# Attention values normalised in place in their PSUM bank, and split from there right behind the normalisation

### What does this kernel compute?

```python
def _lora_linear(x, W, A, B):
    return x @ W + SCALING * (x @ A @ B)
...
q = _lora_linear(hidden_states, Wq, Aq, Bq).reshape(bsz, q_len, NH, HD)
k = _lora_linear(traces, Wk, Ak, Bk).reshape(bsz, t_len, NKV, HD)
v = _lora_linear(traces, Wv, Av, Bv).reshape(bsz, t_len, NKV, HD)
...
scores = jnp.einsum('bhqd,bhtd->bhqt', q, k) / jnp.sqrt(jnp.asarray(HD, q.dtype))
attn = jax.nn.softmax(scores, axis=-1)
context = jnp.einsum('bhqt,bhtd->bhqd', attn, v)
...
out = _lora_linear(context, Wo, Ao, Bo)
return hidden_states + out
```

### What was edited?

The SBUF tile `attn` goes. Norm writes its result back over the pv values in PV_BANK, and at_hi and at_lo read it there. The first pv step of the next unit overwrites the bank, so it now waits for at_lo of the unit before, where it waited for norm. The windows of at_hi and at_lo of units 0, 1 and 2 move. By ORDER this makes, in each engine's own list: ScalarE's at_hi of unit 0 from behind exponential 9 of unit 1 to ahead of it; at_hi of unit 1 from behind exponential 4 of unit 2 (numbers from 0) to behind its exponential 2; at_hi of unit 2 from behind exponential 11 of unit 3 to behind its exponential 8. VectorE's at_lo of unit 0 goes from behind the last maximum of unit 3 to behind its maximum 4; at_lo of unit 1 keeps its place; at_lo of unit 2 goes behind the residual addition that followed it. TensorE's and GpSimd's lists and all of unit 3's places stay.

```diff
-    "at_hi": [(57.36, 76.71), (85.79, 108.05), (150.03, 185.27), (177.03, 205.43)],
-    "at_lo": [(51.62, 91.80), (94.72, 108.41), (113.76, 131.40), (155.56, 178.78)],
+    "at_hi": [(64.40, 66.71), (91.95, 92.40), (126.70, 126.80), (177.03, 205.43)],
+    "at_lo": [(66.00, 66.80), (92.72, 93.41), (127.30, 127.40), (191.56, 192.78)],
...
-        attn, a2 = place("attn", [P, 2, QH], F32, a2)
...
                 if c == 0:
                     pe.wait_ge(v_set, (TC * (b + 1) + 1) // 2)
                     if u:
-                        pe.wait_ge(attn_set, u)
+                        pe.wait_ge(at_lo_set, u)
...
                     act.activation(at_hi[:, h * RH:(h + 1) * RH, b, :],
-                                   attn[:, u % 2, :].rearrange("p (r q) -> p r q", r=RH), ACT.Copy
+                                   ps[:, PV_BANK, 0:QH].rearrange("p (r q) -> p r q", r=RH), ACT.Copy
                                    ).then_inc(at_hi_set, 1)
...
-                    dve.tensor_tensor(attn[:, u % 2, :], ps[:, PV_BANK, 0:QH], inv[:, :], ALU.mult
+                    dve.tensor_tensor(ps[:, PV_BANK, 0:QH], ps[:, PV_BANK, 0:QH], inv[:, :], ALU.mult
                                       ).then_inc(attn_set, 1)
...
-                    dve.tensor_tensor(at_lo[:, heads, b, :], attn[:, u % 2, :].rearrange("p (r q) -> p r q", r=RH),
+                    dve.tensor_tensor(at_lo[:, heads, b, :], ps[:, PV_BANK, 0:QH].rearrange("p (r q) -> p r q", r=RH),
                                       at_hi[:, heads, b, :], ALU.subtract).then_inc(at_lo_set, 1)
```

### What did one profiled run look like?

One profiled execution on the slowest core, in us unless ns is written; L12 is line 12 of the kernel. 1 busy time (PEld: TensorE's weight loads), 2 busy tenths in 40 slices (PEclk: granted clock), 3 DMA queues, 4 the chain that ended last, 5 costly groups with the idle time before them and its releaser, 6 DMA issues.

```text
span 149.8 us, 3057 instructions; the slowest of 8 cores (145.7 to 149.8 us)
## 1 busy us (share of the span) xinstructions
PE 138.5 (92%) x868; PEld 109.9 (73%) x868; DVE 90.8 (61%) x115; ACT 75.7 (51%) x141; POOL 68.1 (45%) x62
## 2 busy tenths in 40 slices
PE   4989999995999999949999999989999999999991
PEld 4889999984999999949998854523567365547870
DVE  0265646549993005664797779886799954757012
ACT  3376569956938120200855787642778574401000
POOL 3042411595544970000003868899669996700000
PEclk9999888999998889996899999977999999999999
DMA  2889999999729987970265929998000000022012
GB/s 77 236 263 267 284 345 287 334 287 285 230 54 196 195 167 182 190 155 15 49 144 122 279 35 266 279 296 215 7 0 4 0 0 0 0 66 61 0 59 64
DMA packets 13630, 22.46 MB, mean 150 GB/s; under 512 B 1816, under 2 KB 9208, under 8 KB 13616
## 3 DMA queue, kind: packets, MB, share of 16 engines
q1 hardware_dynamic: 13328, 22.02, 55.8%
q10 hardware_dynamic: 288, 0.26, 0.5%
HBM read 16.24 MB, written 0.92 MB: 115 GB/s over the span
## 4 chain that ended last, share of the span: by engine, by line
PE 64%; SPq 11%; DVE 6%; DMA 6%; issue 5%; POOL 4%; ACT 1%; DVEq 0%; ACTq 0%
PE ps L512 12%; PE ps L514 12%; PE ps L513 12%; PE ps L608 7%; PE ps L661 7%; PE ps L648 6%; SPq L419 6%; SPq L410 4%; POOL prob_sum L504 4%; DMA wq_raw<-wq 3%; PE ps L680 3%; DMA k_stack<-k_stage_lo 3%; DVE wkv_lo L882 2%; DVE wkv_raw L877 2%; DVE q_stage_lo L911 1%
## 5 line engine op out<-in xcount | busy, mean ns | idle before, releaser
L951 DVE TENSOR_REDUCE maxima<-ps 112x2 f32<-112x750 f32 x32 | 29.3, 937 | 21.1 <-PE ps L608 20.8
L498 POOL TENSOR_TENSOR prob_sum<-probs 125x448 f32<-125x448 f32 x16 | 20.4, 1295 | 28.9 <-ACT probs L854 27.4
L854 ACT ACTIVATE probs<-ps 125x448 f32<-125x448 f32 x48 | 25.0, 542 | 14.1 <-PE ps L648 13.8
L608 PE MATMUL ps<-k_stack,q_stack 96*112 96x376 f32 x64 | 17.8, 360 | 2.8 <-DMA k_stack<-k_stage_lo 1.9
L480 POOL TENSOR_TENSOR ctx_lo<-ctx_raw,ctx_hi 128x376 fp32r<-128x376 f32 (+1 forms) x16 | 16.0, 1032 | 8.5 <-ACT ctx_hi L779 8.3
L512 PE MATMUL ps<-x_hi,wq_hi 128*128 128x224 f32 x64 | 18.7, 292 | 0.5 <-DVE wq_lo L905 0.5
L513 PE MATMUL ps<-x_lo,wq_hi 128*128 128x224 f32 x64 | 18.6, 291 | 0.0
L514 PE MATMUL ps<-x_hi,wq_lo 128*128 128x224 f32 x64 | 18.6, 291 | 0.0
L648 PE MATMUL ps<-q_stack,k_stack 97*125 97x448 f32 x48 | 17.8, 394 | 0.6 <-ACT probs L854 0.5
L905 DVE TENSOR_TENSOR wq_lo<-wq_raw,wq_hi 128x512 fp32r<-128x512 f32 (+1 forms) x17 | 11.6, 685 | 8.6 <-ACT wq_hi L769 8.4
L958 DVE RECIPROCAL inverse<-ps 128x112 f32<-128x112 f32 x16 | 12.1, 814 | 6.9 <-PE ps L680 6.9
(11 more groups left out here) (87 smaller groups left out, 289.9 us busy)
## 6 DMA issues: line engine op xcount, KB each, us to landing
wo_raw<-wo SPq DMA_DIRECT2D x8, 512.0 KB, 7.4
wq_raw<-wq SPq DMA_DIRECT2D x15, 256.0 KB, 7.9
wkv_raw<-wkv SPq DMA_DIRECT2D x8, 256.0 KB, 8.9
q_stack<-q_stage_hi SPq DMA_DIRECT2D x8, 224.0 KB, 3.4
ctx_raw<-ctx_t SPq DMA_DIRECT2D x8, 188.0 KB, 8.8
ctx_raw<-ctx_t SPq DMA_DIRECT2D x8, 187.0 KB, 8.7
x_raw<-x_t SPq DMA_DIRECT2D x8, 112.0 KB, 7.4
q_stack<-q_stage_lo SPq DMA_DIRECT2D x4, 224.0 KB, 3.8
```

The costliest lines, as they stand in the source:

```text
L498: pool.tensor_tensor(prob_sum[:, j, :], probs[:, first % SLOTS, j, :], probs[:, (first + 1) % SLOTS, j, :], ALU.add).then_inc(sum_half, 1)
L608: mm = pe.matmul(ps[0:NQ, NAT_BANKS[n % 2][e], 0:NTE], qst[0:STK, h * JH + j, r, b, :], kst[0:STK, h * JH + j, cols], start=True, stop=True)
L854: act.activation(probs[:, n % SLOTS, j, :], ps[0:TR, S_BANKS[(NS * u + i) % 2], 0:QH], ACT.Exp, scale=SM).then_inc(exp_done, 1)
L951: dve.tensor_reduce(maxima[:, u % 2, 2 * i:2 * i + 2], ps[0:NQ, bank:bank + 2, off:off + NT], AX.X, ALU.max).then_inc(max_done, 1)
```

### How fast was the old version?

| what | value |
|---|---|
| time, median of 3 | 151.78 us (151.24 to 153.47) |
| the profiled execution's own time | 151.72 us |
| its span, slowest core | 149.8 us (all cores 145.7 to 149.8) |
| busy TensorE matmul | 138.5 us, 92% |
| busy VectorE / ScalarE / GpSimd | 90.8 / 75.7 / 68.1 us |
| share of TensorE in the chain that ended last | 64% |
| the page's largest share behind it | 11% DMA-issuing queue |

### What did the forecast say?

From 95 us on TensorE, nearly always busy, was taken to set the pace. Two stops adding to 3.5 us, plus about 0.2 for unit 0's at_hi, less 0.5, gave 155.0 us, 8 times in 10 within 153.0 to 156.6.

### Faster or slower?

Change in run time: +3.9%.

| | median | lowest to highest |
|---|---|---|
| before | 151.53 us | 151.24 to 153.47 |
| changed | 157.92 us | 156.15 to 159.98 |

The ratio is 1.0389 (95% interval 1.0261 to 1.0517): slower.

What follows compares the result with a forecast made beforehand.

Steps and rivals of the forecast that it cites:

- The stop ahead of unit 2's score 5: Exponential 3, held behind unit 1's at_hi, starts 1.4 us late, so TensorE stops for about 1.3 us.
- no slack takes it up before den of unit 2: GpSimd's sums, starting from exponential 4, slip by as much as the stop, so the delay reaches den of unit 2.
- The stop ahead of unit 3's score 11: Exponential 9, held behind unit 2's at_hi, moves score 11 from 128.28 to about 130.5 us, another 2.2 us.
- the two add, as norm slips with den: Unit 2's norm has slipped with den, so the stops ahead of scores 5 and 11 sum to 3.5 us.
- Unit 0's at_hi: Its move in ScalarE's list was put at a cost of 0.2 us or so.
- The later release of the pv bank: Forecast to be hidden behind the stops; no time was given for it.
- The 0.5 us taken off: Returned because GpSimd and VectorE overlap less and at_lo no longer reads SBUF twice.
- The other side: Strongest way to end not slower by 2%: GpSimd's sums speed up, only the 2.2 us stop stays, near 153.8 us.
- the sum counted each stop at its own length: Forecast total: stops of 1.3 and 2.2 us, 0.2 for unit 0's at_hi, 0.5 taken off; 155.0 us expected.

### Why was the prediction right in kind and short in size?

The main cause: the new order puts ScalarE's at_hi, which must wait for norm, ahead of exponentials that were ready, so TensorE stops three times, for 0.8 to 0.9 us ahead of unit 1's score 11, 1.15 ahead of unit 2's score 5 and 2.0 ahead of unit 3's score 11, and on some cores it then runs at half its clock. (The first stop isn't wholly new: the kernel before stood 0.64 to 0.75 us at about that place, for VectorE's maxima.) The order alone, with attn kept in SBUF, took 158.5 us where the changed kernel took 157.9 in its first measurement and 159.0 beside it, and its traces have the same three stops and the same 48.5 us from den of unit 1 to the end at the full clock. With TensorE kept busy through the stops by matmuls whose result nobody reads, and the scores as late as in the changed kernel, the time fell from 159.0 to 154.6 us (its slowest execution, 154.9 us, was below the fastest of eight of the changed kernel, 156.2 us).

- The stop ahead of unit 2's score 5: forecast 1.3 us, measured 1.06 to 1.17, of which 0.9 reached the end. The stop is right in mechanism. The forecast that no slack takes it up before den of unit 2, as GpSimd's sums slip by as much, is wrong: the sums start 1.4 us later and still end at their old time, 19.7 us behind den of unit 1. What is late at den is TensorE itself, and the 0.26 to 0.33 us that it used to wait there for the sums took up part of the stop. Moved alone, unit 1's at_hi made the stretch from den of unit 1 to the end 46.2 instead of 45.3 us.
- The stop ahead of unit 3's score 11: forecast 2.2 us, measured 2.0 idle and 2.3 in the sum. Right; moved alone, unit 2's at_hi made that stretch 47.6 us.
- That the two add, as norm slips with den: right, 0.9 and 2.3 are the 3.2 us seen on all cores that kept their clock; the forecast had 3.5.
- Unit 0's at_hi: forecast 0.2 us, measured about 0.35 (from 11.0 to 11.1 us to 11.4 on the stretch ahead of den of unit 1, at the full clock).
- The later release of the pv bank hidden behind the stops: right. With the old order and the new place it costs a wait of 1.3 us and 1.0 us in all (46.3 to 46.5 us from den of unit 1 to the end, time 153.95 us), with the stops nothing.
- The 0.5 us taken off, because at_lo from PSUM and less overlap would give something back: wrong for this order. At_lo did get shorter (last section), and with the old order GpSimd's sums, for which den of unit 2 waited there, ended 0.36 us sooner. In the new order den waits for TensorE's own late work, and the stretch, 48.5 us, is the same as with at_lo in SBUF.
- The other side, that GpSimd's sums would catch up and give den its old time: the first half came true, the second didn't. GpSimd's first four sums went from 6.84 us in all (core 0 of before) to 5.46 (core 7 of the changed kernel), the whole delay, but den of unit 2 still came 0.9 us late, as it stands behind the stopped score in TensorE's list.
- The step that failed: the sum counted each stop at its own length and had no term for the clock, as if TensorE went on at the same speed. A stop of 2.0 us stood ahead of score 11 on all 32 cores of the four profiles that had it (the changed kernel twice, the new order with attn in SBUF, and before with unit 2's at_hi moved alone). Behind it the granted clock fell to the lower level on 14 of them, which cost about 1.6 us each. On the 32 cores of the four profiles without it (before, the changed kernel with the old order, the changed kernel with its stops filled, and before with unit 1's at_hi moved alone) the clock fell on none between den of unit 1 and the last matmul. The time is that of the slowest of eight cores, and in each of the four profiles with the stop the slowest core was one whose clock had fallen there.

The slowest core of the kernel before (core 0, span 149.8 us) against that of the changed kernel (core 7, 155.5 us) gives the sum. The plain stops cost 3.5 us (3.2 and 0.3), much as forecast. The low clock behind the last stop cost 1.4 us. The low clock on the stretch ahead of den of unit 1 took about 2.5 us on core 7 and 1.3 on core 0 of before, so 1.2 us more. Core 7 had come to that stretch 0.5 us earlier. By this estimate the changed kernel would have taken about 155 us without the clock's two shares, as forecast; they are what lies on top.

The page "TensorE: Matmul & The Clock Gate" of the Trainium skill, section "What's actually happening", states that the array's clock has two levels, 1.2 and 2.4 GHz, and that recent activity decides between them. This case's traces agree: 0.50 of full speed in the window behind the stop, 1.00 again later, and no fall there when the stop was filled with matmuls.

What stays open is why the same 2.0 us stop lowers the clock on one core and not on its neighbour. Its length alone doesn't decide: stops of 1.06 to 1.20 us ahead of score 5 (32 cores) and of 1.3 us for the held bank (8 cores) lowered it on none, while the shorter one of 0.63 to 0.94 us on the stretch ahead of den of unit 1 did so on 5 of 32 cores with at_hi of unit 0 at its old place, on 10 of 24 with the new one, and on none of the 8 on which it was filled. These counts suggest that the new order makes the fall likelier there too, but don't show it. How much of what the filling gave back belongs to the last stop and how much to this first one is open as well. In all three profiles with the whole new order and its stops unfilled, the slowest core had the clock fall in both places: 13.9 to 14.1 us ahead of den of unit 1 (11.4 at the full clock), and 49.9 to 50.1 us behind it.

### What carries over to other kernels?

When an instruction is moved up in an in-order engine's list, look up when its input is ready, not when it is wanted: what stands behind it waits as well, and here one to three exponentials held up behind each moved at_hi stopped TensorE. A stop of TensorE can cost more than its length, here 1.6 us more behind one of 2.0 us, and 1.2 us and more behind some of 0.6 to 0.9: look at the granted clock behind it on every core, since the slowest one sets the time. An engine that is late itself, as TensorE at den of unit 2, gains nothing from a faster supplier. A mark-to-end stretch that is the same on all cores (45.3 us here) tells a cost of 0.9 us that the device times, 2 to 4 us apart from run to run, can't.

### What did the runs show of the hardware?

How long VectorE's at_lo, 128x448 float32, takes depends on where its inputs lie and on what GpSimd does. Before, both inputs were in SBUF; VectorE on core 0:

```profile
103.28 1.73 DVE L968 TENSOR_TENSOR attn_lo<-attn,attn_hi 128x448 fp32r<-128x448 f32 x1
...
112.29 1.47 DVE L968 TENSOR_TENSOR attn_lo<-attn,attn_hi 128x448 fp32r<-128x448 f32 x1
...
130.01 0.63 DVE L968 TENSOR_TENSOR attn_lo<-attn,attn_hi 128x448 fp32r<-128x448 f32 x1 [0.78 <-ACT attn_hi L859]
```

GpSimd was at work during the first two (it had been busy with a weight split since 102.16, and with its sums since 110.00), and ended its last sum, at 130.04, as the third began. With one input in PSUM, at_lo of units 0 and 1 took 0.61 to 0.63 us on all eight cores of all four profiles that have it so (the changed kernel twice, with the old order, and with its stops filled), while GpSimd worked too. The closest pair is the changed kernel and the kernel with its order but attn in SBUF: unit 1's at_lo took 0.62 to 0.63 us in the one and 1.56 to 1.57 in the other, on all cores. Two SBUF inputs beside a busy GpSimd aren't always slow, though: on the other six cores of before unit 0's at_lo took 0.61 to 0.72 us, with GpSimd passing from a sum to a weight split beside it. In the kernel with unit 2's at_hi moved alone, inputs in SBUF, one core shows how far it can go. VectorE, GpSimd and TensorE on core 1:

```profile
102.09 5.31 DVE L968 TENSOR_TENSOR attn_lo<-attn,attn_hi 128x448 fp32r<-128x448 f32 x1
...
102.25 4.67 POOL L490 TENSOR_TENSOR wo_lo<-wo_raw,wo_hi 128x1024 fp32r<-128x1024 f32 x2
...
107.76 0.47 PE L512 MATMUL ps<-wo_hi,attn_hi 128*112 128x512 f32 x1 [3.54 <-DVE attn_lo L968]
```

At_lo lasted a little longer than the two splits that GpSimd did beside it, TensorE waited 3.54 us for it, and ran at 0.72 of its clock on average between 106 and 112 us; that is where this core's 53.7 us come from. The page "VectorE: DVE Perf Modes" of the Trainium skill, section "Two Vector instructions with no wait between them", says that of two SBUF tensor inputs the second is read through an SBUF interface shared with GpSimd. The traces agree with that.

So the values in PSUM had a good side that the order spent: no at_lo that read them was stretched, and with the old order den of unit 2 came 0.36 us sooner. Whether that pays in a kernel whose pv bank isn't needed at once wasn't tried.
